# Output scaling one body later and out of a copy, two items moved out of the head, the decay product in the middle level

**Trace summary.** The page is one execution under the profiler, slowest core; times in us unless marked ns, Lnnn a source line. Parts: engine busy times, 40 slices in busy tenths (PEclk is TensorE's granted clock), DMA queues, the critical chain, the costliest instruction groups (busy, mean ns, idle before and its releaser), DMA issues. The chain is left out here.

```text
span 4754.6 us, 89274 instructions
## 1 busy us (share of the span) xinstructions
PE 4164.6 (88%) x31444; PEld 3297.0 (69%) x31444; DVE 3279.5 (69%) x7394; ACT 2680.5 (56%) x5359; POOL 881.3 (19%) x715
## 2 busy tenths in 40 slices
PE   2699999999999999999999999999999999797994
PEld 1477777777777777777777777777777777685773
DVE  5877777777777777777777777777777777642111
ACT  2566666666666666666666666666666666522220
POOL 3111111111111111111111111111111111121003
PEclk8799999999999999999999999999999999998997
DMA  4000100010001100010001000100010001153222
GB/s 136 5 13 13 20 13 11 12 20 14 13 13 19 15 13 12 11 21 14 13 12 20 12 12 13 20 14 12 12 19 14 13 13 20 35 175 100 79 90 84
DMA packets 496328, 138.81 MB, mean 29 GB/s; under 512 B 419873, under 2 KB 480801, under 8 KB 495361
## 3 DMA queue, kind: packets, MB, share of 16 engines
q1 hardware_dynamic: 484992, 114.09, 11.7%
q0 software_dynamic: 4608, 12.59, 0.8%
q10 hardware_dynamic: 6272, 6.29, 0.4%
HBM read 76.17 MB, written 56.32 MB: 28 GB/s over the span
## 5 line engine op out<-in xcount | busy, mean ns | idle before, releaser
L855 DVE SCALAR_TENSOR_TENSOR cv<-raw,cw,cv 128x512 f32<-128x512 f32 x1386 | 1132.8, 822 | 34.1 <-ACT cv L740 1.4
L568 PE MATMUL pj<-xnT,w_h 128*128 128x512 f32 x1848 | 882.9, 607 | 120.0 <-ACT cv L740 105.5
L739 ACT COPY raw<-pj 128x512 f32<-128x512 f32 x462 | 273.9, 593 | 756.9 <-PE pj L568 756.8
L568 PEld LDWEIGHTS pj<-xnT,w_h 128*128 128x128 f32 x1848 | 320.9, 190 | 416.1 <-issue 254.1
L1021 DVE SCALAR_TENSOR_TENSOR xs<-tb,sm,xs 96x128 f32<-96x128 f32 x512 | 138.0, 339 | 549.6 <-PE tb L665 549.6
L752 ACT ACTIVATE xs<-pj,sm 96x128 f32<-96x128 f32 x1024 | 287.4, 364 | 196.1 <-PE pj L572 196.1
L1049 POOL TENSOR_TENSOR edx<-edx,qmask 96x512 f32<-96x512 f32 x66 | 83.6, 1267 | 1512.5 <-ACT edx L725 1483.5
L748 ACT ACTIVATE kd<-pj,sm 96x128 f32<-96x128 f32 x1024 | 288.1, 364 | 87.8 <-PE pj L572 87.8
L740 ACT ACTIVATE cv<-pj,cw 128x512 f32<-128x512 f32 x462 | 317.5, 687 | 0.0
L568 PE MATMUL pj<-xnT,w_g 128*128 128x512 f32 x256 | 187.0, 872 | 114.8 <-ACT edx L725 114.8
L1061 POOL TENSOR_TENSOR og<-rt,gate 128x512 f32<-128x512 f32 x65 | 104.4, 1607 | 975.1 <-ACT cv L740 713.2
(11 more groups left out here) (282 smaller groups left out, 9205.8 us busy)
## 6 DMA issues: line engine op xcount, KB each, us to landing
o_dram<-og SPq DMA_DIRECT2D x64, 256.0 KB, 3.5
o_in<-o_dram SPq DMA_DIRECT2D x64, 256.0 KB, 4.9
zd_dram<-zl SPq DMA_DIRECT2D x65, 144.0 KB, 2.2
ud_dram<-up SPq DMA_DIRECT2D x520, 9.0 KB
zt<-zd_dram SPq DMA_DIRECT2D x520, 9.0 KB
w1s<-in_L_ffn_w SPq DMA_DIRECT2D x8, 1024.0 KB, 6.4
w2s<-in_L_ffn_w SPq DMA_DIRECT2D x8, 1024.0 KB, 9.9
w_h<-in_w_heads SPq DMA_DIRECT2D x9, 896.0 KB, 5.0
```

The costliest lines, as they stand in the source:

```text
L568: mm = pe.matmul(bank, w, src, start=(h2 == 0), stop=(h2 == KD_ - 1))
L739: act.copy(raw[:, tile, :, CS - 1:], bank)
L855: dve.scalar_tensor_tensor(out=cv[:, tile, :, :], in0=raw[:, tile, :, i:i + C], scalar=cw[:, tile, i:i + 1], in1=cv[:, tile, :, :], op0=AL ...
```

**Timings so far.**

| what | value |
|---|---|
| median of 3 runs | 4763.12 us (4759.19 to 4767.49) |
| the profiled execution's own time, and its span | 4759.15 us, 4754.6 us |
| busy over the span: TensorE, VectorE, ScalarE, GpSimd | 88%, 69%, 56%, 19% |
| from 300 to 4450 us: TensorE busy | 3762.79 of 4150.00 us |
| one ScalarE copy of a PSUM bank, 128x512 (L739) | 593 ns |
| one GpSimd product L1061 (`og`), 128x512 | 1607 ns |
| one body: the first `zn` product (L648) at 1999.92 and again at 2060.16 us | 60.24 us |

**Computes.**

```python
q = _short_conv(x @ Wq, conv_q); k = _short_conv(x @ Wk, conv_k); v = _short_conv(x @ Wv, conv_v)
beta = 2.0 * sigmoid(x @ Wb)
g = -exp(A_log) * softplus(x @ Wa + dt_bias)
q = _l2norm(q) * d ** (-0.5); k = _l2norm(k)          # 3 keys and 3 values for each token

def step(S, inp):
    qt, kt, vt, bt, gt = inp
    S = S * exp(gt)[..., None, None]
    for i in range(nh):
        ki, vi, bi = (kt[:, :, i], vt[:, :, i], bt[:, :, i])
        kS = einsum('bhd,bhde->bhe', ki, S)
        S = S + bi[..., None, None] * (ki[..., None] * (vi - kS)[:, :, None, :])
    return (S, einsum('bhd,bhde->bhe', qt, S))

o = o * rsqrt(mean(o * o, -1) + 1e-05) * rms_weight
o = o * silu(x @ Wg)
return o.reshape(b, t, h * dv) @ Wo
```

**Modification.** Seven edits, all of the attention. (1) ScalarE copies `o_ps` to a new SBUF tile `oc` right after it took the squares, and VectorE scales `oc` and not PSUM. (2) `scale_outputs` moves from the head of the body to behind the `lanes` work, ahead of the products L1021. (3) GpSimd's `gate_outputs` moves from the start of its body to behind `pack`; its `qsq` work now starts the body. (4) `gate` has two buffers, and the store of a chunk is issued one body later, with a dummy slot at `o_dram[0]` in front. (5) The head has four items and not six. (6) The decay products `d` and `s` are in the first half of the middle level and not in the last one. (7) The semaphores follow.

```diff
 ORDER = [4, 5, 6, 0, 1, 2, 3]
-PRE = [("c", 0), ("c", 1), ("vn", 0), ("c", 2), ("vn", 1), ("c", 3)]
-SLOTS = [([("c", 4), ("vn", 2)], [("vn", 3), ("kn", 0)]),
-         ([("c", 5), ("kn", 1)], [("kn", 2), ("c", 6)]),
-         ([("kn", 3), ("d", 0)], [("s", 0), ("g", 0)])]
+PRE = [("c", 0), ("c", 1), ("vn", 0), ("c", 2)]
+SLOTS = [([("c", 3), ("vn", 1)], [("c", 4), ("vn", 2)]),
+         ([("d", 0), ("s", 0)], [("vn", 3), ("kn", 0), ("c", 5)]),
+         ([("kn", 1), ("kn", 2)], [("c", 6), ("kn", 3), ("g", 0)])]
 STREAM = PRE + [s for a, b in SLOTS for s in a + b]
...
         h_dram = nc.dram_tensor("h_dram", [N, D], F32, kind="Internal").ap()
-        o_dram = nc.dram_tensor("o_dram", [H, P, B, T], F32, kind="Internal").ap()
+        o_dram = nc.dram_tensor("o_dram", [H + 1, P, B, T], F32, kind="Internal").ap()
         xe_dram = nc.dram_tensor("xe_dram", [TRASH + N, D], F32, kind="Internal").ap()
...
         xs = sb("xs", [P, B, HD])
-        gate = sb("gate", [P, CB])
+        gate = sb("gate", [P, 2, CB])
+        oc = sb("oc", [P, CB])
         osq = sb("osq", [P, CB])
...
         def _(sp):
-            def store(h, c, it):
-                sp.wait_ge(S["og"], it + 2)
+            def store(h, c, n):
+
+                sp.wait_ge(S["og"], n + 2)
                 sp.sem_inc(S["sp_passed"], 1)
...
 
-            sp.sem_inc(S["stored"], 32)
+            sp.sem_inc(S["stored"], 16)
             blocks_out(0, 0)
...
                     inverses_in(it + 1)
-                    store(h, c, it)
+                    store(h if c == 0 else h + 1, (c - 1) % NC_, it)
+            store(H, NC_ - 1, IT)
             sp.wait_ge(S["stored"], 16 * (IT + 2))
...
                             if lev == 0 and g == 1:
-                                pe.wait_ge(S["t1"], it + 1)
+                                pe.wait_ge(S["oc"], it + 1)
                             for j in range(8):
...
 
+                pe.wait_ge(S["item_out"], base + NS)
                 outputs(0)
...
                 updates(3)
-                pe.wait_ge(S["oqs"], it + 1)
+                pe.wait_ge(S["oqs"], it + 2)
                 pe.matmul(rms_ps, t["one_d"][:, :], osq[:, :], start=True, stop=True).then_inc(S["rms"], 1)
...
                     act.wait_ge(S["og"], it + 1)
-                    ins = act.activation(gate[:, :], bank, ACT.Silu)
+                    ins = act.activation(gate[:, u, :], bank, ACT.Silu)
                 elif kind == "kn":
...
                 act.activation(osq[:, :], o_ps, ACT.Square).then_inc(S["osq"], 1)
+                act.wait_ge(S["t1"], it + 1)
+                act.copy(oc[:, :], o_ps).then_inc(S["oc"], 1)
                 silu(4, it + 2, u)
...
                 act.wait_ge(S["rms"], it + 1)
+                act.wait_ge(S["og"], it + 2)
                 act.activation(rt[:, :], rms_ps, ACT.Sqrt, bias=t["eps_rms"][:, :]).then_inc(S["rt"], 1)
...
 
+                dve.wait_ge(S["oc"], n + 1)
                 dve.wait_ge(S["rt"], n + 1)
...
                 dve.wait_ge(S["rr"], n + 1)
-                dve.tensor_tensor(rt[:, :], o_ps, rt[:, :], ALU.mult).then_inc(S["t1"], 1)
+                dve.tensor_tensor(rt[:, :], oc[:, :], rt[:, :], ALU.mult).then_inc(S["t1"], 1)
 
...
             dve.memset(kd[R:, :, :], 0.0).then_inc(S["pad"], 1)
-            dve.memset(o_ps, 0.0)
+            dve.memset(oc[:, :], 0.0).then_inc(S["oc"], 1)
             dve.memset(rt[:, :], 1.0).then_inc(S["rt"], 1)
...
                                   ).then_inc(S["sdec"], 1)
-                scale_outputs(it)
                 conv(0, it + 2, h, c)
...
                 lanes(it + 1)
+                scale_outputs(it)
                 for g in range(4):
...
 
-            def gate_outputs(n):
+            def gate_outputs(n, v):
                 pool.wait_ge(S["stored"], 16 * (n + 1))
                 pool.wait_ge(S["t1"], n + 1)
-                pool.tensor_tensor(og[:, :], rt[:, :], gate[:, :], ALU.mult).then_inc(S["og"], 1)
+                pool.tensor_tensor(og[:, :], rt[:, :], gate[:, v, :], ALU.mult).then_inc(S["og"], 1)
 
...
             pool.wait_ge(S["gpad"], 1)
+            pool.sem_inc(S["oqs"], 1)
             make_gtri(0)
...
             pool.memset(yc[:, :, :], 0.0).then_inc(S["zc"], 1)
-            pool.memset(gate[:, :], 0.0).then_inc(S["gate"], 1)
+            pool.memset(gate[:, :, :], 0.0).then_inc(S["og"], 1)
             mask_q(0)
...
             mask_q(1)
-            pool.wait_ge(S["gate"], 1)
+            pool.wait_ge(S["og"], 1)
 
...
                 make_gtri(it + 2)
-                pool.wait_ge(S["item_out"], it * NS + N0)
-                gate_outputs(it)
-
+
+                pool.wait_ge(S["oqs"], it + 1)
                 pool.tensor_tensor(qsq[:, :].rearrange("p (b c) -> p b c", c=C), kq[:, u, :, R:], kq[:, u, :, R:],
...
                 pack(it + 1, 1 - u)
+                pool.wait_ge(S["item_out"], it * NS + N0)
+                gate_outputs(it, 1 - u)
                 pool.wait_ge(S["osq"], it + 1)
...
             pool.wait_ge(S["item_out"], IT * NS + N0)
-            gate_outputs(IT)
+            gate_outputs(IT, 1)
 
...
                 for hh in range(H):
-                    src = o_dram[hh].rearrange("p (g b) t -> p g (b t)", b=GT_ // T)
+                    src = o_dram[hh + 1].rearrange("p (g b) t -> p g (b t)", b=GT_ // T)
                     sp.dma_start(o_in[:, u, hh, :], src[:, bass.ds(g, 1), :].rearrange(
```

More of the change, by code:

```diff
@@ L445, in attention @@
             "t1", "sn", "y", "xo", "silu", "osq", "oqs", "rt", "gtri", "qm", "diag", "qsq",
-            "og", "stored", "passed", "sp_passed", "gate", "ud", "ul", "lane", "lanes", "zd", "zc", "zl", "p2l", "yl", "upc", "pad", "gpad")}
+            "og", "stored", "passed", "sp_passed", "gate", "ud", "ul", "lane", "lanes", "zd", "zc", "zl", "p2l", "yl", "upc", "pad", "gpad", "oc")}
         S["w"], S["wc"], S["wg"] = head["loaded"], head["loaded_c"], head["loaded_g"]
```

**Outcome.** Faster: a run takes 1.5% less time than it did.

The changed kernel takes 4691.85 us (4 runs, 4682.25 to 4696.81) against 4761.15 us (4 runs, 4759.17 to 4767.49) before: the ratio is 0.985, with a 95% interval of 0.9831 to 0.9868, so faster by 1.5%. The profiled execution has a span of 4687.4 us.

The account below looks back on a forecast made before the run. TensorE was taken to bound the body; its idle time falls from 4.9 to 3.7 us, 1.2 us in each of 64 bodies, 77 us, four fifths counted: 4702 us, range 4640 to 4748.

Parts of the forecast that it names:

- The wait for the mask goes: Ahead of the first `zn` product: TensorE's 1.44 us wait for VectorE's mask should vanish with the scaling out of the head.
- The wait for the exponentials goes: Ahead of the gate projection: the 1.79 us wait should go, as the middle level's second product runs during ScalarE's exponentials.
- What is given back: New waits in each body: 0.7 us for the system matrix, 0.9 and 1.0 us for banks, 0.3 us for the copy.
- The bank waits behind three items in a row: In the middle and last levels: three items meet ScalarE's pace, a bank wait of about 0.9 us each, summed as 0.9 and 1.0.
- The wait for VectorE's system: At the first level: TensorE arrives before VectorE finishes the system matrix, GpSimd's squares running beside it; about 0.7 us.
- The copy ahead of the last silus: Before the last three silus: a new 0.6 us copy delays the next body's first products by about 0.3 us.
- The short head: Head without two items: one of two bank waits of about 0.8 us goes; TensorE reaches the first level early, about 0.7 us.
- The sum: TensorE's idle time in each body: 4.9 us becomes 3.7 us, so 1.2 us less in each of 64 bodies, 77 us.
- The way to a slower kernel: Middle level's exponentials stay exposed, GpSimd's squares stretch system work by 1.55 us: 0.6 us more per body, 4800 us; chance 0.09.

**Why the prediction was right on the time, and where its sum was not.**

The main cause of the gain is that the scaling of the outputs left the head of the body. With the copy and the moved scaling alone, in the old order of the items, the kernel took 4637.36 us against 4763.05 us before: about 94 us of this is shorter bodies and 32 us TensorE's clock. The new order of the items, which the change brings too, gives 54 us of that back, and the full change takes 4691.85 us. The new order alone, with the scaling left in the head, took 5187.34 us. The new order itself has a good part and a bad one: with the scaling moved, putting the decay products in the middle level took the kernel from 4637.36 to 4535.81 us, and shortening the head took it from there to 4691.85 us.

**The wait for the mask goes: right.** The prediction said that TensorE waited 1.44 us ahead of the first level's second product because VectorE did the reciprocal and the scaling first, and that these would cost nothing in VectorE's idle stretch. After the change that wait is gone and VectorE still idles 5.57 us behind the scaling. With the scaling moved alone, a body whose clock does not fall went from 60.23 to 58.74 us, 1.49 us less.

**The wait for the exponentials goes: wrong.** The prediction let the 1.79 us ahead of the gate projection vanish once the decay product stood in the middle level. It shrank to 0.65 us ahead of the transposes `vn`: ScalarE's table load of 1.28 us began only when the decay products had ended, though ScalarE had been idle for 1.91 us. The move is worth something: with the decay products back in the last level a body takes 60.75 us and not 59.78 us, and the kernel 4755.03 us and not 4691.85 us.

**What is given back: three terms near, one far.** The bank waits behind three items in a row were put at 0.9 and 1.0 us and measured 0.78 and 0.83 us of idle time. The wait for VectorE's system was put at 0.7 us and is 1.01 us. The copy ahead of the last silus was put at 0.3 us; the next body's first products start 1.08 us after those of the sum of squares, against 0.96 us before, so it costs 0.12 us.

**The short head: its terms near, the loss unseen.** The prediction took off one bank wait of about 0.8 us for the shorter head and gave back 0.7 us for VectorE's system and 0.9 and 1.0 us for the three items in a row. By its own terms the short head costs 1.8 us in a body, but it never set them against each other. With the head of six items put back, and the decay products kept in the middle level, the kernel took 4535.81 us and a body 57.60 us against 59.78 us: the short head with its three-item stretches costs 2.18 us in a body. It takes one wait of 0.83 us away and brings three, of 1.01, 0.78 and 0.83 us. The system matrix is ready at the same point of VectorE's work whatever the head holds, so items taken out of the head only uncover the wait for it.

**The sum: 4.9 us of idle time to 3.7 us, 1.2 us for a body; measured 4.89 to 4.10 us, and a body only 0.45 us shorter.** The largest term that the prediction missed is the 0.65 us left of the wait for the exponentials, which it had at nothing. In 63 bodies 0.45 us is 28 us and not the 61 us that the prediction counted, after it had struck off a fifth. That the bodies gained less than the idle time is in part the copy's 0.12 us. The other part is that a wait costs more than the idle time shown: the `vn` transposes start 3.55 us after the product before them, where such a product alone takes 2.68 us to the next start, 0.87 us for a wait shown as 0.65 us. In the same way the 1.44 us wait before cost 1.61 us. So the number of waits counts beside their sum, and the change made five of four.

**TensorE's clock: not in the prediction.** Before the change the granted clock fell from full speed to its lower level (2.4 to 1.2 GHz) in 42 of 63 bodies, and such a body took 61.9 us and not 60.2 us; after it, in 22 bodies. From 157.0 to 75.1 us at half speed is 41 us, more than the 28 us of shorter bodies. So the time, 4691.85 us against 4702 us forecast, was met partly by luck, with the help of a term that the sum did not have. That the clock hangs on what TensorE does in its waits was shown by filling one. In the kernel before, six extra matmuls in the 1.79 us wait ahead of the gate projection moved the falls to the wait for the mask and made the kernel slower, 4787.25 us. With the scaling moved, where the mask is no longer waited for, the same six matmuls left no body with a fall, and the kernel went from 4637.36 to 4596.27 us while its bodies stayed at 58.74 us. The length of a single wait does not decide it: the change's own falls stand behind waits of 0.65 and 0.78 us, and the kernel without a fall still has two waits of 0.83 us in each body. What tips a body over stays open. The Trainium skill ("TensorE: Matmul & The Clock Gate", What's actually happening) says that the clock follows how busy TensorE has been of late; the kernels at 4637.36 and 4596.27 us agree. The one at 4787.25 us has the same extra matmuls and 218.5 us at the lower level against 157.0 us without them, so more work in a body is not enough by itself.

**The way to a slower kernel: half of it came.** The prediction had a slower outcome, some 4800 us, with the exponentials exposed in the middle level and VectorE's work on the system stretched by GpSimd. Exposed were 0.65 us of the exponentials. Stretched it was, by 0.95 us where 1.55 us had been allowed, which before was the cost of two GpSimd products beside the convolution, the gate's and the squares: the time from the sum of squares to the end of `up` went from 11.50 us to 12.45 us. Both are inside the 59.78 us.

**What to carry to other kernels.**

Work that has slack goes to where its engine is idle behind something else; that alone was worth 2.6% here. What fills the time until another engine's result is ready should stay there: two items taken out of the head uncovered the wait behind it, and the items had to run somewhere else, three in a row through two buffers. Try each part of such a change by itself, because the sum hid that the new order cost 54 us, 1.1% of the time, and the short head in it 156 us, and compare bodies at the same clock.

**What was not expected of the hardware.**

- The clock fell behind single TensorE waits that are short: 1.79 us (before, for the exponentials), 1.43 us (with that wait filled, for the mask), 0.65 and 0.78 us (after the change, in 22 of 63 bodies) and 0.65 us (with the head of six items back, in 7). In such a stretch sixteen matmuls took 2.76 us and not 1.52 us, and four of 128x512 took 3.68 us and not 1.98 us. Filling one of two long waits made it worse (4787.25 against 4763.05 us); where the other was gone, filling it made the falls vanish. With the new order alone and its wait of 4.4 us the clock fell in every body, 10.2 us long at the median. Why a body with the same instructions sometimes has a fall and sometimes not stays open.
- GpSimd's product beside VectorE slows some instructions and not others. With the squares moved beside the start of the system work, the changed kernel's VectorE shows:

```profile
2008.97 1.19 DVE L847 TENSOR_SCALAR raw<-raw,keep 128x336 f32<-128x336 f32 x1
2010.19 1.11 DVE L878 TENSOR_TENSOR up<-edx,ident 32x512 f32<-32x512 f32 x1
...
2011.42 0.55 DVE L885 TENSOR_TENSOR up<-wa_,ident 96x384 f32<-96x384 f32 x1
```

The same three took 0.40, 0.69 and 0.55 us before. The last one reads one operand from PSUM, and runs when GpSimd's work had nearly ended, so it shows little by itself. The Trainium skill ("SBUF — State Buffer", Who interferes with whom) says that a VectorE instruction with two inputs in SBUF contends with a GpSimd instruction that reads SBUF; the second of the three, from 0.69 to 1.11 us, agrees.
- A table load of 1.28 us ran ahead of its input for the gate's silu (at 2052.32 us, while the projection ran from 2051.34 us for 1.98 us) but waited for it for the exponentials (idle 1.91 us, then the load). No run here tells why, and what an earlier load would bring was not tried.
